# Attention scores as four matmuls of 32 stationary columns each

**Profile.** The page is one execution under the profiler, slowest core; times in us unless marked ns, Lnnn a source line. Parts: engine busy times, 40 slices in busy tenths (PEclk is TensorE's granted clock), DMA queues, the critical chain, the costliest instruction groups (busy, mean ns, idle before and its releaser), DMA issues.

```text
span 1345.2 us, 20154 instructions
## 1 busy us (share of the span) xinstructions
PE 1220.9 (91%) x7192; PEld 506.8 (38%) x7192; DVE 1047.1 (78%) x2746; ACT 721.1 (54%) x919; POOL 334.8 (25%) x561
## 2 busy tenths in 40 slices
PE   5768999999999999699979789999999999987996
PEld 4432223333333332556645223233333323344664
DVE  6767898988998862678863778899899989429876
ACT  2433446676676678333342444467676667853332
POOL 2332200132310122243433211111322111214343
PEclk9976899999999999899999678899999999998999
DMA  4353000300200000000025210011002000000000
GB/s 164 118 165 94 2 1 1 85 12 2 83 13 1 2 2 1 1 32 1 1 77 188 87 50 1 1 32 64 3 20 78 2 1 1 2 1 1 1 32 32
DMA packets 31540, 48.96 MB, mean 36 GB/s; under 512 B 7245, under 2 KB 24143, under 8 KB 31431
## 3 DMA queue, kind: packets, MB, share of 16 engines
q1 hardware_dynamic: 25376, 41.95, 10.1%
q0 software_dynamic: 5488, 5.34, 1.3%
q10 hardware_dynamic: 576, 0.39, 0.1%
HBM read 32.56 MB, written 14.68 MB: 35 GB/s over the span
## 4 chain that ended last, share of the span: by engine, by line
PE 72%; DVE 13%; DMA 5%; POOL 3%; ACT 3%; issue 3%; SPq 1%; ACTq 0%; POOLq 0%; DVEq 0%
PE ps L940 69%; DVE m_tile L833 3%; DMA k_parts<-parts 2%; DVE ps L835 2%; DMA q_stack<-m_rows 2%; POOL q_stack L508 2%; DVE region_p L693 1%; DVE stats L680 1%; ACT region_p L622 1%; PE ps L1080 1%; DMA q_parts<-parts 1%; DVE region_p L891 1%; PE ps L935 1%; DMA causal<-in_causal 1%; DVE region_p L807 1%
## 5 line engine op out<-in xcount | busy, mean ns | idle before, releaser
L622 ACT ACTIVATE region_p<-ps 128x1024 f32<-128x1024 f32 (+3 forms) x640 | 541.6, 894 | 322.6 <-PE ps L940 319.3
L833 DVE TENSOR_REDUCE m_tile<-ps 128x1 f32<-128x512 f32 x768 | 501.7, 685 | 72.6 <-PE ps L940 69.5
L940 PE MATMUL ps<-k_stack,q_stack 96*128 96x512 bf16 (+3 forms) x1280 | 394.8, 371 | 24.1 <-DVE m_tile L833 7.8
L940 PE MATMUL ps<-q_stack,k_stack 99*128 99x512 bf16 (+3 forms) x1280 | 336.3, 358 | 13.2 <-DMA q_stack<-m_rows 10.4
L940 PE MATMUL ps<-region_p,v_all 128*17 128x512 f32 (+3 forms) x2560 | 296.3, 536 | 4.4 <-POOL region_p L513 4.4
L835 DVE CUSTOM_DVE_ANT_0 ps<-ps,causal 128x128 f32<-128x128 f32 (+3 forms) x512 | 248.4, 498 | 41.2 <-PE ps L940 39.3
L940 PEld LDWEIGHTS ps<-k_stack,q_stack 96*128 96x128 bf16 x1280 | 110.4, 99 | 357.6 <-DVE m_tile L833 158.8
L940 PEld LDWEIGHTS ps<-q_stack,k_stack 99*128 99x128 bf16 x1280 | 114.8, 100 | 151.8 <-ACT region_p L622 44.5
L513 POOL TENSOR_SCALAR_AFFINE_SELECT region_p<-region_p 128x512 f32<-128x512 f32 x128 | 81.1, 635 | 301.6 <-ACT region_p L622 301.1
L940 PE MATMUL ps<-region_a,w_ffn 128*128 128x512 f16 x512 | 123.5, 386 | 6.2 <-DVE region_a L725 5.2
L656 ACT ACTIVATE k_stack<-ps,cols 128x512 f32<-128x512 f32 x64 | 44.0, 688 | 127.3 <-PE ps L940 127.2
(11 more groups left out here) (93 smaller groups left out, 901.7 us busy)
## 6 DMA issues: line engine op xcount, KB each, us to landing
k_parts<-parts SPq DMA_DIRECT2D x16, 384.0 KB, 7.8
q_parts<-parts SPq DMA_DIRECT2D x16, 384.0 KB, 7.6
q_stack<-q_parts SPq DMA_DIRECT2D x32, 192.0 KB
k_stack<-k_parts SPq DMA_DIRECT2D x32, 192.0 KB
q_stack<-q_parts SPq DMA_DIRECT2D x32, 128.0 KB
k_stack<-k_parts SPq DMA_DIRECT2D x32, 128.0 KB
X<-in_x SPq DMA_DIRECT2D x4, 512.0 KB, 6.9
q_stack<-q_parts SPq DMA_DIRECT2D x32, 64.0 KB
```

The source lines that it names most:

```text
L622: nc.scalar.activation(probs[:, o.j % SLOTS, 2 * o.hp:2 * o.hp + 2, o.off:CH], psT[:, o.k % 2, :, o.off:CH], ACT.Exp, scale=SCALE).then_in ...
L833: nc.vector.tensor_reduce(maximum, scores, AX.X, ALU.max).then_inc(s.ring_free, 1)
L940: return pe.matmul(o, a, b, start=first, stop=last)
```

**Old kernel.**

| | before |
|---|---|
| median of 3 runs (lowest to highest) | 1348.41 us (1347.86 to 1353.01) |
| profiled execution: time, span | 1347.0 us, 1345.2 us |
| granted TensorE clock, mean | 0.945 |
| PE busy, matmul records | 1220.9 us (91%), 7192 |
| PEld busy, weight loads | 506.8 us (38%), 7192 |
| VectorE (DVE) busy | 1047.1 us (78%) |
| ScalarE (ACT) busy | 721.1 us (54%) |
| GpSimd (POOL) busy | 334.8 us (25%) |
| chain that ended last: PE, DVE, DMA | 72%, 13%, 5% |

**Task.**

```
scores = jnp.einsum('bhqd,bhkd->bhqk', q_full, k_full) * scale
scores = jnp.where(causal[None, None], scores, -jnp.inf)
probs = jax.nn.softmax(scores, axis=-1)
y = jnp.einsum('bhqk,bhkd->bhqd', probs, v)
```

**Change tried.** Every S and every T matmul, which had 128 stationary columns, becomes four, each with 32 of those columns. Part j writes PSUM partitions 32j to 32j+31 of the same bank. All four read the same moving columns. The semaphore is raised by the last part. The transposes and the value products stay as they are.

```diff
+            def column_tiles(o, a, b):
+
+                for j in range(P // 32):
+                    ins = mm(o[32 * j:32 * j + 32], a[:, 32 * j:32 * j + 32], b, True, True)
+                return ins
...
-                        ins = mm(bank[:, 0:n], q_stack[0:NSTACK, o.g % 2, o.Q, o.h, o.r * P:(o.r + 1) * P],
-                                 k_stack[0:NSTACK, o.g % 2, o.c, o.h, 0:n], True, True)
+                        ins = column_tiles(bank[:, 0:n], q_stack[0:NSTACK, o.g % 2, o.Q, o.h, o.r * P:(o.r + 1) * P],
+                                           k_stack[0:NSTACK, o.g % 2, o.c, o.h, 0:n])
                         ins.then_inc(s.ring_filled, 1)
...
-                            ins = mm(psT[:, o.k % 2, h, o.off:CH],
-                                     k_stack[0:KROWS, o.g % 2, o.kt // TPC, hh, o.kt % TPC * P:(o.kt % TPC + 1) * P],
-                                     q_stack[0:KROWS, o.g % 2, o.Q, hh, o.off:CH], True, True)
+                            ins = column_tiles(
+                                psT[:, o.k % 2, h, o.off:CH],
+                                k_stack[0:KROWS, o.g % 2, o.kt // TPC, hh, o.kt % TPC * P:(o.kt % TPC + 1) * P],
+                                q_stack[0:KROWS, o.g % 2, o.Q, hh, o.off:CH])
                         ins.then_inc(s.t_filled, 1)
```

**Outcome.** Faster: a run takes 3.0% less time than it did.

The changed kernel takes 1308.35 us (median of 4 runs, 1307.40 to 1312.36) against 1348.13 us before (a fourth run joined the three of the table), a ratio of 0.9699 with a 95% interval of 0.9679 to 0.9720: 40 us less. The profiled execution of it took 1312.36 us, its span is 1310.6 us. TensorE now has 14872 matmul records for 7192.

A forecast was written before the change was run, and what follows sets the result against it. The prediction took TensorE to bound the two attention stages. From 1348 us it took off 65 for turns, added 5 for narrow diagonal scores and 12 for VectorE: 1300 us, range 1268 to 1352.

The forecast's parts named there:

- TensorE paces the attention: In the two attention stages TensorE sets the pace, busy 124 of 125 us and 115 of 120 us.
- Size of a pair of turns: Between score and value matmul shapes, each turn costs about 0.12 us; each group of value products has two, 0.24 us.
- Saving before other engines and the split: In attention, 320 groups x 0.24 = 77 us of turns; about 65 us should go, as transposes keep the old shape.
- Cost of the split: Four parts of a score run side by side; only diagonal scores of 128 to 384 columns lose, an estimated 5 us.
- What VectorE keeps back: In stretches like the first, VectorE paces TensorE through three banks, keeping back another 12 us or so.
- The way to a slower kernel: Split scores: sustained short pairs at 67 ns add about 140 us, ending near 1410 us; chance of slower 0.21.

**Why the prediction was right.**

The forecast was 1300 us, range 1268 to 1352; measured were 1308 us. The main cause of the 40 us is that TensorE no longer changes between matmuls of 128 stationary columns (scores) and matmuls in column tiles (value products). Each such change had cost 0.09 us going into a group of value products and 0.12 us coming out, and 296 of each are gone; added up over the trace, they took 61 us. Waits for VectorE took back 15 to 16 us of it, and new changes of shape around the transposes 5. Shown by: with whole scores left alone and the value products made whole instead, the kernel took 1302 us; with split scores and whole value products it took 1384 us.

The Trainium skill, "TensorEngine Tiling (Array Packing)", section Tiling Modes, has it that changing the tiling mode, and not merely the tile, drains TensorE. The traces agree that a change costs time: with one shape throughout, the values started 0.22 us after a full score and the next score 0.86 us after the values, against 0.31 and 0.98 us with two. Whether this time is the drain itself, or the next weight load that is held up by it, no run here separates.

Point by point:

- **TensorE paces the attention: right in the main.** It was busy 82 of 82 us in the stretch from 412 us on, and the attention shortened by 41 us with the same work on the other engines. VectorE held it up even before the change: with each row maximum taken over half the columns, the kernel before became about 15 us faster.
- **Size of a pair of turns: forecast 0.24 us, measured 0.21.** The 0.12 us into the values was read near the attention's end, where four full transposed scores started 0.97 us before the values. After the change the same place (1148.05 to 1149.02) still shows 0.97 us, since ScalarE's exponentials set the pace there (four take 3.77 us, and the two groups that need them 3.95). The sound reading was a lone score ahead of the values, 0.31 us for 0.213 us of stream.
- **Saving before other engines and the split: forecast 65 us, 56 found.** The forecast was 77 us for 320 pairs of turns, less 12 for the transposes that keep the old shape. On either side 24 of the 320 groups of values have a transpose or another group as neighbour, so 296 pairs went; they held 61 us. The turns that now stand between transposes and scores took back 5 us. In the last three steps of each layer a group saved only 0.09 us, since ScalarE's exponentials set the pace there; the forecast had no term for that.
- **Cost of the split: forecast 5 us for narrow scores, none found.** The four parts of a narrow score run side by side too: 16 parts over 128 columns have records of 0.40 us in all, four whole scores 0.39. With half the row maximum in both kernels, the time that passes between one score and the next beyond their columns sums to 84.7 us with split scores and 85.5 with whole ones. The kernel with whole scores and whole values, which has one shape throughout, took 6 us less than the changed one; its trace has 7.1 us less around the transposes.
- **What VectorE keeps back: forecast 12 us, measured 15 to 16.** With half the row maximum the change saved 54.7 us rather than 40; the time between scores grew by 15.6 us with the full maximum and not at all with half. In the longest stretch of layer 1 (172 us before) VectorE was busy 88% of the time before and 92% after, and the three banks between it and TensorE turn that into waits.
- **The way to a slower kernel: did not occur.** A sustained stream of short pairs of weight load and matmul was to be issued at 67 ns a pair, a price that no row had shown. 16 pairs over 512 columns took 0.87 us, 54 ns each, no longer than the columns need; over 128 columns 16 parts all started within 0.18 us.

The terms as found, 1348 - 61 + 5 + 0 + 16, give 1308 us. The sum missed by 8 us because three errors cancel in part: 9 us less saving from turns and 4 us more held back by VectorE, against 5 us for a cost of the split that did not come. So the number came out better than its terms.

**What to carry to other kernels.**

Where TensorE paces a stretch and alternates between whole matmuls and matmuls in column tiles, count the changes of shape and compare starts around them with the columns streamed; here a pair of changes cost 0.21 us, and 296 pairs were 61 us, 4.5% of the time. One shape for all is the cure, whichever it is: splitting wide matmuls cost nothing that these traces show, and turns remain wherever a matmul, here a transpose, keeps the other shape. Splitting makes it worse, not better, if the neighbours have the other shape: with split scores beside whole values the kernel took 1384 us. Take the size of a turn where no other engine ends the wait, and look at the engine that is next: VectorE at 88% kept back a quarter of the gain.

**What the runs showed of the hardware.**

- Four bf16 matmuls of 32 stationary columns that read the same moving columns run side by side: the four parts of a score start about 0.01 us apart at most (187.954 to 187.964 us in the changed kernel), and 16 of them over 512 columns, with their 16 weight loads, started 0.87 us ahead of the next block, as long as four whole ones. Over 128 columns the parts of successive scores start 0.055 us apart (from 957.52 us on), for 0.053 us of stream.
- The turn out of the values was longer with whole fp32 values of 128 columns beside split scores (0.19 us) than with tiled values of 17 columns beside whole scores (0.12 us). Which of the drain and the next weight load makes the difference was not tested.
- Weight loads ran ahead under the stream of the matmul before as long as the shape stayed the same, 0.22 us ahead of the values after the change; across a change of shape the values' load began 0.01 us before its matmul (188.14 and 188.15).
- Whole matmuls of 128 by 128 columns, each with a weight load of its own, came almost as fast as their columns: in the kernel with whole scores and whole values, four transposed scores of 128 queries started 0.055 to 0.06 us apart (from 1147.87 on), for 0.053 us of stream.
